# One gate instead of two for the gathers of an edge tile in a graph transformer layer

## The diff under test

The first gate of tile t now waits for all weighings of tile t-2, and the second gate is gone. The number and the order of the gathers stay as they are.

```diff
@@ def tile(t, b), block gpsimd @@
                             lead = pool.value_load(info[0:1, bass.ds(t, 1), 3], min_val=0, max_val=GS - 1)
-                            older = None if isinstance(t, int) and t < 2 else groups_before(pool, t - 2)
-                            if older is not None:
-                                gate(pool, msg_ready, older + 2, passed)
+                            if not (isinstance(t, int) and t < 2):
+                                gate(pool, msg_ready, groups_before(pool, t - 1), passed)
                             gate(pool, ld_rec[b], 8 * (t - b) + 16, passed)
...
                                 fetch_tile(t + 1, 1 - b)
-                            if older is not None:
-                                gate(pool, msg_ready, groups_before(pool, t - 1), passed)
-
                             def further(k):
```

## The program it belongs to

```
N, C, HEADS, HD, E = 6250, 256, 8, 32, 106250        # E: edges with both directions and loops, sorted by dst
xn = layernorm(x)
h = (xn @ W.T).reshape(N, HEADS, HD)
enc = relu(edge_attr @ edge_W.T + edge_b)             # per edge
alpha = sum(h[src] * a_src) + sum(h[dst] * a_dst) + sum(enc * h[dst])
alpha = leaky_relu(alpha, 0.2)
attn = segment_softmax(alpha, dst)
x = x + segment_sum(h[src] * attn, dst) + bias + linear_attention_mix(xn)
x = x + mixture_of_experts_ffn(layernorm(x))          # 8 experts, top 2
```

## The kernel as it stood

| what | value |
|---|---|
| median of 3 runs | 3130.47 us (3126.76 to 3150.34) |
| profiled execution | 3126.56 us, span 3124.8 us |
| busy PE, DVE, ACT, POOL | 2134.9, 1496.7, 594.0, 1264.0 us |
| gathers on POOL, L820 | 847, 953 ns each |
| DVE idle before its scoring, L1059, x230 | 493.9 us, of it 306.3 us put down to PE's encoding, L875 |
| PE idle before the encoding, L875, x403 | 373.4 us, of it 225.3 us put down to ACT's copy of the turned records, L993 |
| first and last softmax sum, L1103 | 286.4 and 1971.9 us: the edge stage |

### One profiled run, no edit

How to read it: one execution, slowest core, us unless ns; L and a number is a source line. 1 busy time by engine, 2 the same in 40 slices (tenths; PEclk the granted TensorE clock), 3 DMA queues, 4 the chain that set the end, 5 groups by cost and what they waited for, 6 DMA issues and landing times. The chain is left out here.

```text
span 3124.8 us, 34341 instructions
## 1 busy us (share of the span) xinstructions
PE 2134.9 (68%) x8646; PEld 1565.4 (50%) x8704; DVE 1496.7 (48%) x3029; ACT 594.0 (19%) x1504; POOL 1264.0 (40%) x1251
## 2 busy tenths in 40 slices
PE   6894666565665565655655455665449999999996
PEld 4672333343343343433433333454448888888885
DVE  6844556565556566655565555565521122121121
ACT  3541111111111111111111100132212222222221
POOL 5155454545454454554455554144522221121221
PEclk7996666767677777776776677776669999999998
DMA  8353333333333333333333332244322222222224
GB/s 262 128 191 115 96 94 89 95 90 98 86 99 87 93 97 91 96 93 90 93 93 99 91 92 82 70 139 132 114 83 62 62 37 63 63 36 60 62 37 106
DMA packets 170259, 294.00 MB, mean 94 GB/s; under 512 B 30330, under 2 KB 128740, under 8 KB 169380
## 3 DMA queue, kind: packets, MB, share of 16 engines
q0 software_dynamic: 71312, 179.36, 22.6%
q1 hardware_dynamic: 83468, 87.27, 9.1%
q10 hardware_dynamic: 15368, 26.22, 2.5%
HBM read 217.79 MB, written 81.35 MB: 96 GB/s over the span
## 5 line engine op out<-in xcount | busy, mean ns | idle before, releaser
L820 POOL DMA_INDIRECT hbuf<-table,recb x847 | 806.8, 953 | 798.7 <-issue 586.1
L1059 DVE SCALAR_TENSOR_TENSOR prod<-psum,hd 128x1024 f32<-128x1024 f32 x230 | 281.1, 1222 | 493.9 <-PE psum L875 306.3
L884 PE MATMUL psum<-msg,ident 128*128 128x256 f32 x1840 | 457.7, 402 | 63.8 <-DVE msg L1070 62.9
L884 PEld LDWEIGHTS psum<-msg,ident 128*128 128x128 f32 x1840 | 373.3, 205 | 152.1 <-DVE msg L1070 78.9
L1509 POOL DMA_INDIRECT acc<-yo,id_now x104 | 161.6, 1554 | 640.2 <-DVE yo L1782 612.9
L875 PE MATMUL psum<-ew,recT 128*128 128x512 bf16 x403 | 164.8, 513 | 373.4 <-ACT recT L993 225.3
L1572 PE MATMUL psum<-f_xT,fw 128*128 128x256 f32 x1664 | 381.1, 388 | 32.4 <-issue 19.0
L1582 PE MATMUL psum<-fw,hT 128*128 128x256 f32 x1664 | 367.8, 379 | 0.0
L1572 PEld LDWEIGHTS psum<-f_xT,fw 128*128 128x128 f32 x1664 | 322.7, 195 | 83.6 <-issue 22.1
L1582 PEld LDWEIGHTS psum<-fw,hT 128*128 128x128 f32 x1664 | 312.1, 190 | 40.3
L1623 ACT ACTIVATE hT<-psum,fb 128x256 f32<-128x256 f32 x416 | 194.9, 473 | 601.7 <-PE psum L1572 525.1
(11 more groups left out here) (311 smaller groups left out, 2406.9 us busy)
## 6 DMA issues: line engine op xcount, KB each, us to landing
xr<-xs SPq DMA_DIRECT2D x53, 260.0 KB, 2.7
hbuf<-table,recb POOLq DMA_INDIRECT x847
fw<-in_w ACTq DMA_DIRECT2D x12, 1024.0 KB
table<-tab SPq DMA_DIRECT2D x49, 136.0 KB
hd<-hperm ACTq DMA_DIRECT2D x49, 136.0 KB
recs<-rec ACTq DMA_DIRECT2D x3, 2216.0 KB, 8.4
xnd<-xn SPq DMA_DIRECT2D x49, 128.0 KB
xrow<-xnd SPq DMA_DIRECT2D x49, 128.0 KB
```

The source lines that it names most:

```text
L820: pool.indirect_dma_start(hbuf[:, b, s, :], None, table, bass.IndirectOffsetOnAxis(ap=rec_i[:, b, s, REC // 2 - 1:REC // 2], axis=0)).then ...
L884: mm = pe.matmul(AC[:, 0:C], ident[:], msg[:, k % MR, s, :], start=(k == 0 and s == 0), stop=False, skip_group_check=True)
L1059: v.scalar_tensor_tensor(out=prod[:, k % 2, :, :], in0=Z[k % 2], scalar=0.0, in1=bc(hd[:, b, 0:C], 1, GS), op0=ALU.max, op1=ALU.mult).then ...
```

## Measured

Run time went up by 3.2%.

The changed kernel took 3234.45 us, median of 10 runs (3216.12 to 3256.63), beside 3134.55 us before in the same sessions: ratio 1.0317, 95% interval 1.0283 to 1.0351. It is slower by about 100 us. The profiled spans are 3219.3 and 3124.8 us, 94.5 us apart.

The account below looks back on a forecast made before the run. A tile was taken as bound by its front, not by GpSimd. Lost early start about zero, plus 25 tiles by 1.5 us (nearly 40 us), less a few, gave about +35 us: 3165 us, range 3095 to 3270 us.

Parts of the forecast that it names:

- The first step: Edge stage: the last gather ends near 1241.6, not 1232.8, with 14 us to spare; lost early start costs about zero.
- The second step: Tile's front: all gathers lie from the last weighing over the whole front, ending about 7 us later; gathers slow turning.
- The step that failed: Tile's front: 0 to 3 us a tile for about half of 49 tiles, 25 by 1.5 us, nearly 40 us.
- the later part of a tile, free of gathers: Second half of a tile: free of gathers, so a little (a few us) is taken off the nearly 40 us.
- the front: After a tile's last weighing: TensorE turns the next records, ScalarE copies, TensorE encodes, VectorE idles; said to bound a tile.
- the middle of a tile: Encoding and scoring beside gathers: gains 1 us in each of 49 tiles, about 3085 us; faster by over 1%: 0.15.
- gathers need not hold the turning to their end: Turning of records in a later tile: copy came at 1230.98 although gathers went on until 1232.8.

## Afterwards

### Why the prediction was too small

**What was right.** The first step was that the rows still come in time: in the tile that was read, the last gather ended 22.8 us ahead of VectorE's first reading of the rows and was to be 14 us ahead after the change. In the changed kernel it ended 9.7 to 22.7 us ahead in tiles 2 to 46, there is no wait for gathered rows among VectorE's waits, and when all gathers were held back further still, until the next records were turned, the kernel took 3161 us and not more than the 3234 of the change. The second step was the direction: all gathers of a tile now lie from the last weighing of the buffer's old rows on, where TensorE turns (transposes) the next edge records, and TensorE is slow beside gathers.

**The main cause of the measured 3.2%.** At some places of its program TensorE's results hardly come while GpSimd issues gathers, VectorE then waits for them, and the change moves the first batch of gathers from where TensorE's slowness cost less to where it costs more. It was shown with one batch alone: with the second batch left out of both kernels, so that each has the same 5 to 8 gathers a tile, the kernel before took 2578.4 us and the changed one 2740.4 us, VectorE waited 88.7 us before its scorings in the one and 237.9 us in the other, and a turning of the records took 0.65 us without gathers beside it and 7.9 us with them. VectorE's waits say the same of the full kernels: 190 us more before the scoring, 20 more before the weighing, 125 less before a tile is closed, 86 us in all, where the edge stage grew by 85.3 us.

**The step that failed: the size, 0 to 3 us a tile for about half of the tiles, 25 tiles by 1.5 us, about +35 us in all.** Of the 48 stretches from one tile's softmax to the next, 32 grew, by 4.0 us on average, and 16 shrank, by 2.6. The time between the softmax starts of tiles 1 and 22 grew from 642.8 to 687.3 us, 2.1 us for each of 21 tiles, and that between tiles 22 and 46 from 916.9 to 941.8, 1.0 us for each of 24. Up to tile 1 another 13.2 us were lost (301.2 to 314.4), 4.5 of them ahead of the first softmax, and behind tile 46 11.8. 44.5 + 24.9 + 13.2 + 11.8 = 94.4 us. So two thirds of the tiles pay, where half were counted, and those that pay lose on average over twice the 1.5 us.

**Also wrong: that the later part of a tile, free of gathers, would give a little back.** In tiles 22 to 46 the gathers last 20 us and more behind the last weighing and are in that later part. The front there, from the last weighing to the first scoring of the next pass, did shrink, from 16.1 to 11.8 us, but the stretch from the second scoring to the third grew from 5.5 to 11.1 us. What came back is elsewhere: the closing of the tiles, which waits for TensorE's last sums, lost its 124.7 us of waiting. In tiles 1 to 21 the semaphore of those sums came 16.1 us behind the last weighing before and 3.2 us after, now that hardly a gather runs ahead of them. The forecast had no term for that gain and none for the 190 us against it, only for their difference, by guess.

**The mechanism was taken too narrowly.** The slowness was counted as a cost in the front alone; the middle of a tile was to gain, if anything. With the kernel before changed so that the second batch is held until the records are turned, the front of tiles 22 to 46 fell to 8.9 us, yet the kernel took 3161.5 us against 3139, since TensorE's results stayed out in the middle of the tile instead, for most of the gathers' run: with all gathers of the changed kernel held in the same way, a scoring came at 1310.8, 2.9 us after the last gather had ended at 1307.9. And the prediction read from one late tile that gathers need not hold the turning to their end. In 20 of the tiles 1 to 21 of the kernel before they did: the copy of the turned records came 2.1 to 3.7 us after the last gather's end.

**What stays open.** What in a gather slows TensorE isn't settled, nor whether its matmuls wait or only the signal of their end is late: in one tile the transpositions are recorded some 2.8 us apart, in another all eight within 0.62 us with the copy 10.7 us behind their start. It is not the bytes: with a quarter of each row gathered the queue's share fell from 28.1% to 11.0% and the edge stage took 45 us more. SyncE shows the same ailment. Its register instructions at the loop's head, line 107, with minimum, median and longest in ns, in the kernel before, in the changed one and with all gathers held until the records are turned:

```profile
L107 SPq FUSED_REGOPS  x23: 8/41/719, 334.8 to 1860.7; - x23
```

```profile
L107 SPq FUSED_REGOPS  x23: 6/128/728, 333.6 to 1943.0; - x23
```

```profile
L107 SPq FUSED_REGOPS  x23: 41/41/55, 327.2 to 1890.3; - x23
```

An instruction of 41 ns takes up to 728 in the two kernels where gathers are issued at the loop's head, and never over 55 in the one where none are. That looks like instructions that arrive late. The Trainium skill, "Runtime: NRT & Kernel Launch", section "Instruction fetch mechanics", says that a taken branch to outside the engine's instruction window has to fetch its target by DMA first. The queues don't bear it out here: the page of the profile has queues of instruction packets, and between 700 and 1975 us of the kernel before only these moved anything, so whether such a fetch is what the gathers delay was not shown.

```profile
q0 software_dynamic: 33261, 98.53, 28.5%
q1 hardware_dynamic: 14544, 13.24, 3.3%
q10 hardware_dynamic: 4608, 4.46, 1.2%
```

### What to carry to other kernels

When a gate only decides when a queue of transfers is issued, ask two things: whether the data still come in time, and beside which work of the other engines the issuing now falls. Here the data still came 9.7 us early or more, and the second cost 100 us. If a small instruction group takes far longer from its start to its waiter than its busy time (0.62 us of transpositions, 10.7 us to the copy), lay the timeline of the issuing engine beside it, and check by leaving transfers out while all compute stays. Moving the transfers off one such place may only move the stall to the next.

### What the runs showed that was not expected

- TensorE's time for eight transpositions was 0.65 us with no gathers beside it and 7.9 to 10.7 us with them. A start in the records isn't a finish: the semaphore's waiter shows it.
- With the second batch of gathers left out and all compute kept, the kernel fell by 16.6%, from 3083.1 to 2578.4 us, and VectorE's wait for encodings from 483.4 to 88.7 us. Gathers that VectorE's waits never name cost the kernel before some 500 us.
- Moving a quarter of the bytes with as many gathers did not help, and the stage took 45 us more.
- SyncE's register instructions took up to 0.73 us beside gathers in place of 0.04.
